# V rows stored by position, the first attention pass reordered, and all seventeen shared units ahead of the routed tiles

### What is the reference?

```python
h = concat([tok(x), txt(x_txt)], axis=1)             # [64, 68, 192]
h = h + attn(layernorm(h))
h = h + ffn(layernorm(h))

def attn(x):
    y, _ = fq_act(x @ fq_weight(w_qkv).T + b_qkv)    # min and max over all of q, k and v
    q, k, v = split_heads(y)                         # 12 heads of 16
    a, s = fq_act(q @ k.T * 16 ** -0.5)
    o, _ = fq_act(int_log_softmax(a, s) @ v)
    return fq_act(o @ fq_weight(w_proj).T + b_proj)[0]

def ffn(x):
    shared = relu(x @ w_fc_sh) ** 2 @ w_proj_sh
    scores = sigmoid(x @ router_w.T)
    idx = top_k(scores + balance_bias, 2)
    routed = sum over the two chosen experts e of
             weight_e * (relu(x @ w1[e]) ** 2 @ w2[e])
    return shared + routed
```

### What was edited?

V's DRAM array becomes [position, sequence, channel]; an image unit is stored in three transfers instead of one, and each of the four loads reads whole runs. The loads are issued between ScalarE's chunks 1 to 4 of the first attention pass instead of ahead of it. In that pass the last four positions are done first, with a semaphore of their own, the two parts of q and k are signalled one by one, and the loops over chunks on ScalarE, VectorE and GpSimd are written out instead of being hardware loops. The first loop has 29 steps instead of 30, with its last layer norm and last unit one step earlier; the subtraction that splits expert weights moves from GpSimd to VectorE. SHARED_FIRST goes from 10 to 17.

```diff
-SHARED_FIRST = 10
+SHARED_FIRST = 17
...
-        v_dram = nc.dram_tensor("v_rows", [B, N, C], F32, kind="Internal").ap()
+        v_dram = nc.dram_tensor("v_rows", [N, B, C], F32, kind="Internal").ap()
...
-        STEPS = 30
+        STEPS = 29
         (XSTEP: the last three x at step 25 instead of 26; UNITS_AT: unit 15 at step 27 instead of 28)
...
-                        sp.dma_start(v_dram[4 * t:4 * t + 4, NI:N, :], vst[:, e % 2, k, :])
+                        sp.dma_start(v_dram[NI:N, 4 * t:4 * t + 4, :].rearrange("n b c -> b n c"), vst[:, e % 2, k, :])
...
-                    sp.dma_start(v_dram[16 * q:16 * q + 16, 0:NI, :].rearrange("b (h w) c -> b h (w c)", w=GRID)[:, :, 3 * C * half:3 * C * (half + 1)],
-                                 vst[0:96, e % 2].rearrange("p w c -> p (w c)"))
+                    for w in range(3):
+                        sp.dma_start(v_dram[0:NI, 16 * q:16 * q + 16, :].rearrange("(h w) b c -> b h w c", w=GRID)[:, :, 3 * half + w, :],
+                                     vst[0:96, e % 2, w, :])
...
-            for q in range(4):
-                act.dma_start(yv[:, 16 * q:16 * q + 16, :], v_dram[16 * q:16 * q + 16].rearrange("b n c -> n b c")).then_inc(sem("v_in"), 16)
+            def load_v(q):
+                act.dma_start(yv[:, 16 * q:16 * q + 16, :], v_dram[:, 16 * q:16 * q + 16, :]).then_inc(sem("v_in"), 16)
...
-            def to_halves(c, par, half):
+            def to_halves(c):
                 wait(act, "qk_chunk", c - 1)
+                wait(act, "qk_whole", c - 1)
+                for k, (q, _, _, rows, _) in enumerate(QKPARTS):
+                    last = ident_(qt[rows, par, k, :, 2 * NQ:2 * NQ + NL], q[rows, b8, NQ:N], ...)
+                last.then_inc(sem("left_added"), 1)
                 for k, (q, kk, _, rows, krows) in enumerate(QKPARTS):
                     ...
-                                               (t[rows, :, 2 * NQ:2 * NQ + NL], q[rows, b8, NQ:N], rows, Q_INV),
-                last.then_inc(sem("q_added"), 1)
-            pipeline(act, [(to_halves, 0)], 8)
+                    last.then_inc(sem("q_added"), 1)
+            for c in range(8):
+                to_halves(c)
+                if 1 <= c < 5:
+                    load_v(c - 1)
...
-            def leftovers(c, par, half):
-                pool.wait_ge(sem("q_rounded"), c + 1)
+            for c in range(8):
+                pool.wait_ge(sem("left_whole"), c + 1)
...
+            def split_low(k):
+                dve.wait_ge(sem("w_high"), k + 1)
+                tt(wst[:, k % 2, 1, :], WCH[k], wst[:, k % 2, 0, :], ALU.subtract).then_inc(sem("w_low"), 1)
```

More of the change, by code:

```diff
@@ L210, in program @@
         bv_mask = R2[0:3, 16592:16594]
-        STEPS = 30
-        XSTEP = [k // 2 for k in range(16)] + [6 * q + 8 + w // 3 for q in range(3) for w in range(6)] + [23, 23, 23, 26, 26, 26]
-        UNITS_AT = {2: 0, 3: 1, 4: 2, 5: 3, 6: 4, 7: 5, 10: 8, 11: 9, 16: 10, 17: 11, 22: 12, 23: 13, 24: 6, 25: 14, 26: 7, 28: 15}
+        STEPS = 29
+        XSTEP = [k // 2 for k in range(16)] + [6 * q + 8 + w // 3 for q in range(3) for w in range(6)] + [23, 23, 23, 25, 25, 25]
+        UNITS_AT = {2: 0, 3: 1, 4: 2, 5: 3, 6: 4, 7: 5, 10: 8, 11: 9, 16: 10, 17: 11, 22: 12, 23: 13, 24: 6, 25: 14, 26: 7, 27: 15}
         UNIT_ORDER = [UNITS_AT[k] for k in sorted(UNITS_AT)]
@@ L245, in v_stores @@
         def v_stores(e):
-            return 16 * sum(2 if UNIT_ORDER[k] < 8 else 1 for k in range(e % 2, e, 2))
+            return 16 * sum(2 if UNIT_ORDER[k] < 8 else 3 for k in range(e % 2, e, 2))
         def item(e, i):
@@ L586, in store_v @@
                     for k, t in enumerate(unit_tiles(u)):
-                        sp.dma_start(v_dram[4 * t:4 * t + 4, NI:N, :], vst[:, e % 2, k, :]).then_inc(sem(f"v_saved{e % 2}"), 16)
+                        sp.dma_start(v_dram[NI:N, 4 * t:4 * t + 4, :].rearrange("n b c -> b n c"), vst[:, e % 2, k, :]).then_inc(sem(f"v_saved{e % 2}"), 16)
                 else:
                     q, half = divmod(u - 8, 2)
-                    sp.dma_start(v_dram[16 * q:16 * q + 16, 0:NI, :].rearrange("b (h w) c -> b h (w c)", w=GRID)[:, :, 3 * C * half:3 * C * (half + 1)],
-                                 vst[0:96, e % 2].rearrange("p w c -> p (w c)")).then_inc(sem(f"v_saved{e % 2}"), 16)
+                    for w in range(3):
+                        sp.dma_start(v_dram[0:NI, 16 * q:16 * q + 16, :].rearrange("(h w) b c -> b h w c", w=GRID)[:, :, 3 * half + w, :],
+                                     vst[0:96, e % 2, w, :]).then_inc(sem(f"v_saved{e % 2}"), 16)
             for s in range(STEPS + 1):
@@ L596, in _ @@
                     load_images(2 + s // 6)
-                if s - 1 in WSTEP:
-                    store_split(WSTEP.index(s - 1))
+                if s - 2 in WSTEP:
+                    store_split(WSTEP.index(s - 2))
                 if s in (7, 13, 19, 25):
@@ L606, in _ @@
                 sp.wait_ge(sem(f"v_saved{a}"), v_stores(16 + a))
+                sp.wait_ge(sem(f"w_stored{a}"), 16 * sum(WCH_DMAS[a::2]))
             barrier(sp, "sp")
@@ L616, in load_four @@
                 if par == 0:
+                    sp.wait_ge(sem("qk_whole"), half + 1)
                     sp.wait_ge(sem("qk_chunk"), half + 1)
@@ L641, in load_rest @@
                     sp.wait_ge(sem(f"st_qk{k}"), 24 * 48)
-                for a in range(2):
-                    sp.wait_ge(sem(f"w_stored{a}"), 16 * sum(WCH_DMAS[a::2]))
                 sp.dma_start(hf, h_dram.rearrange("(i p) c -> p i c", p=P)).then_inc(sem("hf"), 16)
@@ L718, in by_patch @@
                                  ximg[:, q % 2].rearrange("p c (r w v) -> p c r w v", w=GRID, v=PATCH)[:, :, :, wp, :]).then_inc(sem("by_patch"), 1)
-            def split_low(k):
-                pool.wait_ge(sem("w_high"), k + 1)
-                pool.tensor_tensor(wst[:, k % 2, 1, :], WCH[k], wst[:, k % 2, 0, :], ALU.subtract).then_inc(sem("w_low"), 1)
             by_patch(0)
@@ L728, in _ @@
                     by_patch(s + 2)
-                if s in WSTEP:
-                    split_low(WSTEP.index(s))
             reduce_pair(Q_MX, "q_minmax")
             barrier(pool, "pool")
-            def leftovers(c, par, half):
-                pool.wait_ge(sem("q_rounded"), c + 1)
+            for c in range(8):
+                pool.wait_ge(sem("left_whole"), c + 1)
                 for k, (_, _, QK, rows, _) in enumerate(QKPARTS):
@@ L739, in leftovers @@
                         wait(pool, "scored", 4 * c - 2)
-                    last = pool.tensor_tensor(QK[rows, bass.ds(c * 8, 8), 2 * NQ:3 * NQ].rearrange("p b (h i) -> p b h i", i=NL),
-                                              qt[rows, par, k, :, 2 * NQ:2 * NQ + NL].unsqueeze(2).to_broadcast([rows.stop, 8, 16, NL]),
+                    last = pool.tensor_tensor(QK[rows, c * 8:c * 8 + 8, 2 * NQ:3 * NQ].rearrange("p b (h i) -> p b h i", i=NL),
+                                              qt[rows, c % 2, k, :, 2 * NQ:2 * NQ + NL].unsqueeze(2).to_broadcast([rows.stop, 8, 16, NL]),
                                               headmask[rows, k, :].unsqueeze(1).unsqueeze(3).to_broadcast([rows.stop, 8, 16, NL]),
@@ L744, in leftovers @@
                 last.then_inc(sem("qk_chunk"), 1)
-            pipeline(pool, [(leftovers, 0)], 8)
             reduce_pair(A_MX, "a_minmax")
@@ L877, in _ @@
                     copy(rws[0], rwT).then_inc(sem("rw_high"), 1)
-                if s >= 1 and s - 1 in LN_STEP:
+                if s >= 1 and s - 1 in LN_STEP[:-1]:
                     roots(LN_STEP.index(s - 1))
@@ L892, in _ @@
                     act.wait_ge(sem("t_stored"), 16 * 16)
+                if s == LN_STEP[-1]:
+                    roots(len(LN_STEP) - 1)
                 if s in UNITS_AT:
@@ L895, in _ @@
             barrier(act, "act")
-            for q in range(4):
-                act.dma_start(yv[:, 16 * q:16 * q + 16, :], v_dram[16 * q:16 * q + 16].rearrange("b n c -> n b c")).then_inc(sem("v_in"), 16)
-            def to_halves(c, par, half):
+            def load_v(q):
+                act.dma_start(yv[:, 16 * q:16 * q + 16, :], v_dram[:, 16 * q:16 * q + 16, :]).then_inc(sem("v_in"), 16)
+            def to_halves(c):
+                par = c % 2
                 wait(act, "qk_chunk", c - 1)
-                b8 = bass.ds(c * 8, 8)
+                wait(act, "qk_whole", c - 1)
+                b8 = slice(c * 8, c * 8 + 8)
+                for k, (q, _, _, rows, _) in enumerate(QKPARTS):
+                    last = ident_(qt[rows, par, k, :, 2 * NQ:2 * NQ + NL], q[rows, b8, NQ:N], scale=sc[rows, Q_INV:Q_INV + 1], bias=sc[rows, T2:T2 + 1])
+                last.then_inc(sem("left_added"), 1)
                 for k, (q, kk, _, rows, krows) in enumerate(QKPARTS):
@@ L905, in to_halves @@
                                                (t[rows, :, NQ:2 * NQ], q[rows, b8, 0:NQ], rows, Q_OD),
```

(39 more changed lines are left out.)

### What does the profiler show before the change?

The page is one execution under the profiler, slowest core; times in us unless marked ns, Lnnn a source line. Parts: engine busy times, 40 slices in busy tenths (PEclk is TensorE's granted clock), DMA queues, the critical chain, the costliest instruction groups (busy, mean ns, idle before and its releaser), DMA issues.

```text
span 1038.4 us, 19846 instructions
## 1 busy us (share of the span) xinstructions
PE 629.9 (61%) x6470; PEld 465.8 (45%) x6470; DVE 692.8 (67%) x1768; ACT 506.5 (49%) x914; POOL 259.6 (25%) x251
## 2 busy tenths in 40 slices
PE   3699899777007771588888863222212599758561
PEld 2699677665004440254555542121111377546341
DVE  3446675678119998799999998984705375346265
ACT  3122576565054531488888874452401278447330
POOL 2122112230011110122322221007273400421455
PEclk9699898889555555555555555555555699879676
DMA  7952044332232220222222228102021325446244
GB/s 189 268 159 79 13 117 125 87 95 60 68 99 62 77 77 0 51 38 40 40 40 45 41 20 290 53 1 77 20 80 58 115 72 153 142 119 184 84 118 118
DMA packets 153695, 92.75 MB, mean 89 GB/s; under 512 B 88568, under 2 KB 145472, under 8 KB 153504
## 3 DMA queue, kind: packets, MB, share of 16 engines
q1 hardware_dynamic: 141408, 68.94, 25.6%
q0 software_dynamic: 7856, 19.68, 6.3%
q10 hardware_dynamic: 4368, 3.34, 1.1%
HBM read 45.62 MB, written 31.85 MB: 75 GB/s over the span
## 4 chain that ended last, share of the span: by engine, by line
PE 22%; DVE 21%; issue 16%; SPq 14%; another core or an unknown queue 11%; ACT 7%; ACTq 3%; DMA 2%; POOL 2%; DVEq 0%; POOLq 0%
PE ps L1757 17%; SPq L633 7%; ACT R L789 5%; ACTq L897 3%; DVE M L1340 2%; DVE M L1341 2%; SPq L612 2%; SPq L611 2%; SPq L613 2%; POOL R L782 1%; ACT R L792 1%; DVE R L1714 1%; DMA M<-R 1%; PE ps L2027 1%
## 5 line engine op out<-in xcount | busy, mean ns | idle before, releaser
L1757 PE MATMUL ps<-R 128*128 128x256 f16 (+9 forms) x2064 | 327.9, 311 | 90.5 <-issue 38.8
L1757 PEld LDWEIGHTS ps<-R 128*128 128x128 f16 (+5 forms) x2064 | 228.9, 132 | 161.5 <-issue 115.8
L789 ACT ACTIVATE R<-ps 128x768 f16<-128x768 f16 (+7 forms) x257 | 159.9, 650 | 168.9 <-remote 78.1
L1757 PE MATMUL ps<-M 32*128 32x68 bf16 (+4 forms) x1192 | 101.7, 245 | 123.0 <-DMA M<-R 88.4
L1757 PEld LDWEIGHTS ps<-M 32*128 32x128 bf16 (+3 forms) x1192 | 65.6, 116 | 175.3 <-issue 82.7
L792 ACT ACTIVATE R<-R,sc 128x512 f16<-128x512 f32 (+11 forms) x107 | 83.8, 838 | 117.1 <-POOL R L740 45.7
L782 POOL DMA_INDIRECT R<-y_by_tile,M x68 | 65.5, 963 | 147.9 <-DMA y_by_tile<-R 96.3
L754 POOL TENSOR_TENSOR R<-R,M 128x884 f32<-128x884 f32 x32 | 53.2, 1662 | 148.8 <-ACT M L935 148.8
L773 POOL DMA_INDIRECT x_by_expert<-R,M x68 | 66.2, 974 | 88.3 <-DVEq L1633 68.5
L789 ACT ACTIVATE R<-R 128x512 f16<-128x512 f32 (+4 forms) x121 | 64.0, 548 | 37.8 <-issue 17.7
L1757 PE MATMUL ps<-M,R 128*128 128x8 f16 (+3 forms) x358 | 40.7, 240 | 57.5 <-issue 25.9
(11 more groups left out here) (291 smaller groups left out, 1019.3 us busy)
## 6 DMA issues: line engine op xcount, KB each, us to landing
R<-x_by_expert SPq DMA_DIRECT2D x41, 192.0 KB
y_by_tile<-R SPq DMA_DIRECT2D x41, 192.0 KB
R<-in_x_dram SPq DMA_DIRECT2D x12, 576.0 KB, 8.7
M<-R SPq DMA_DIRECT2D x16, 260.0 KB, 2.3
M<-R SPq DMA_DIRECT2D x32, 130.0 KB, 2.1
R<-w_split SPq DMA_DIRECT2D x1, 4032.0 KB, 23.1
R<-v_rows ACTq DMA_DIRECT2D x4, 816.0 KB
R<-h_rows SPq DMA_DIRECT2D x1, 3264.0 KB, 14.1
```

What stands on the lines that cost most here:

```text
L789: return act.activation(out_, in_, ACT.Copy)
L1757: return pe.matmul(o, a, b, start=start, stop=stop, skip_group_check=True)
```

### How fast was the old version?

| | before |
|---|---|
| median of three runs | 1040.24 us |
| the profiled execution: its own time, its span | 1040.17 us, 1038.4 us |
| busy: TensorE (PE), VectorE (DVE), ScalarE (ACT), GpSimd (POOL) | 629.9, 692.8, 506.5, 259.6 us |
| chain that ended last, by engine | PE 22%, DVE 21%, issue 16%, SPq 14%, another core or an unknown queue 11%, ACT 7% |
| mean granted clock of TensorE, of full speed | 0.675 |

### Faster or slower?

The edit cost 0.88% of the run time.

| | before | after |
|---|---|---|
| median, 13 runs each | 1038.73 us (1035.15 to 1049.86) | 1049.19 us (1044.95 to 1054.09) |
| ratio to the kernel before, with its 95% interval | | 1.0088 [1.0058, 1.0118] |
| the profiled execution: its own time, its span | 1040.17 us, 1038.4 us | 1049.45 us, 1047.6 us |
| busy: PE, DVE, ACT, POOL | 629.9, 692.8, 506.5, 259.6 us | 615.1, 701.3, 506.2, 248.2 us |

The kernel became about 1% slower. The page of the kernel after: the span, the queue that carries V's loads (packets, MB, share of 16 engines' span), and the chain by engine.

What follows compares the result with a forecast made beforehand. It took ScalarE's queue, issuing V's loads after the first loop, and GpSimd's gathers at the kernel's end to decide. About -32 us ahead of the expert stage and +10 us in it gave -22 us: 1018 us, range 1004 to 1033.

Steps and rivals of the forecast that it cites:

- about 28 us of issue leave the chain: After the first loop's barrier: ScalarE's issues of V's four loads shrink and move behind other work, removing about 28 us.
- the shorter first loop: Ahead of the first attention pass: the first loop, made shorter, was estimated to save 3 us.
- the writing of 1,088 short rows per load: ScalarE's queue after the first loop: writing these rows was taken as why three issues held it 7.8, 10.7 and 9.9 us.
- The loads share the queues with the staging copies, which may cost 2 us: First attention pass: V's moved loads share queues with the staging copies, a possible cost of 2 us.
- The finer signals only shorten its start: First attention pass, held to be VectorE's (34.9 us busy of 35): finer signals shorten only its start, saving 3 us.
- +16 us for the seven units: Expert stage: seven shared units moved ahead of the routed tiles make those begin and end 16 us later.
- 6 us of them given back: Expert stage: late gathers wait for VectorE additions that the trailing units held up; 6 us of the delay comes back.
- +10 net: Expert stage: the delay from the seven shared units, less what comes back, adds 10 us.
- the other side: V's loads or three-fold image stores move their cost; about 4 of 32 us left, seven units cost full 16: 1052 us.

### Why was the prediction wrong?

**The main cause.** The change took V's loads off ScalarE's path and put them on the path of the staging copies, the transfers that bring q and k to TensorE. A load of 68 rows kept only about four of the sixteen transfer engines busy (0.27 of sixteen), at 80 to 90 GB/s, which makes some 10 us for each, in the old layout as in the new. With the loads in the middle of the first attention pass, the copies of its first chunks waited behind them: 49 us of the chain are three such waits, where the kernel before had one of 6.7 us, and the smallest copy landed after 12.9 us instead of 2.0. Cutting each load into 64 and 4 rows, with nothing else changed, took 23.5 us off the kernel after (1049.19 to 1025.66 us). The same cut in the kernel before, without any of the change, gave 1016.47 us.

**That about 28 us of issue leave the chain** was right: ScalarE's first chunk came 36.5 us earlier (293.35 to 256.81 us in the two traces), 29 us of it because the loads were no longer issued ahead of it; the four new issues held the queue for 0.25 to 0.52 us each. The other 7.5 us came before, where the shorter first loop was put at 3. That size is uncertain: the old loop's end lies at 260.7 and 264.3 us in two traces, and with the new one the first chunk starts between 255.2 and 259.2 us in four.

**The reason given, the writing of 1,088 short rows per load, was wrong in the main.** In the kernel before with only the cut, as many short rows took half the time (14.25 us instead of 28.97), and in the kernel before the first load, which had none ahead of it, held the queue for 0.52 us. The profile before had a row against it, which had been read for idleness only: during those 29 us the transfer engines were busy to 0.27 of sixteen at 80 GB/s, about four engines' worth. The Trainium skill ("DMA: Bandwidth & Descriptors", the section on why a DMA increments its semaphore by 16) says that a transfer uses the largest number of engines up to 16 that divides the slowest dimension of both sides; by that rule it is 4 for 68 rows and 16 for 64. The packets agree: 16 ends beyond the runs for four loads of 68 rows, 80 for four pairs of 64 and 4.

**"The loads share the queues with the staging copies, which may cost 2 us" is the step that failed.** It was priced as if loads with long runs were over at once. From ScalarE's first chunk to the rounding of V the pass took 102.2 us before and 142.9 us after, 40.8 us more. With the loads cut it took 121.1 us, 21.8 less; with GpSimd put back behind VectorE as well, 113.8 us. So the sharing cost at least 21.8 us where 2 were put down. About 12 of the 40.8 us remain; in those runs the chain still waited about 8 to 10 us three times for copies, but no run shows that this is all of the rest.

**"The finer signals only shorten its start" (3 us) had the wrong sign.** They let GpSimd start a chunk's last positions while VectorE rounds the rest, and VectorE is what bounds the pass behind its third chunk. Its two later rounding operations grew from 474 and 361 ns to 1270 and 1057 ns, 1.5 us a chunk; with the loads cut, making GpSimd wait again brought them back and took 8.3 us off (1025.66 to 1017.33 us). The Trainium skill ("SBUF — State Buffer", on SBUF's two separate sides) says that VectorE and GpSimd share a pair of ports, which one of them holds for a whole instruction while the other, if it needs the pair, waits. The trace fits that, since GpSimd's first operation, too, took 1.49 us there and 1.05 us alone; that it is these ports they wait for, no run shows.

**The expert stage was forecast well**: +16 us for the seven units, 6 us of them given back, +10 net. The first routed tile was stored 16.3 us later, the last gather was issued 9.1 us later, and putting ten units back took 8.9 us off the kernel after and left it level with the kernel before. What was given back is, as forecast, waiting for VectorE: behind the first gather it fell from 32.4 to 14.1 us, while the waiting for stored tiles rose from 21.6 to 33.4, 6.5 us less in sum.

The sum was -32 for all that lies ahead of the expert stage and +10 for that stage. It came out as about +1 (its first matmuls on the chain at 827.26 against 826.44 us) and +9. The stretch between the rounding of V and the expert stage, which the sum left alone, was 3.4 us shorter; no run shows why. The forecast also named the other side, that the loads only move their cost to the next wait, for 1052 us. On the loads that is what happened, and it was held for unlikely: "within 1%", where the kernel came out at 0.9% slower, had a chance of 0.14, and slower by more than that 0.04. Once the loads are cut, the rest of the change gains nothing: with GpSimd put back too the kernel took 1017.33 us, the kernel before with the cut 1016.47. The cut together with ten units ahead was not run.

### What carries over to other kernels?

An issuing queue that is held for microseconds may be waiting for the transfer ahead of it: read the busy share of the transfer engines beside it, and if it is a quarter of sixteen, look at the number of rows before moving or reshaping anything. A slow transfer that is moved off one engine's path lands on whatever else uses the same transfer engines; price it there with its whole duration. And work that is started earlier on GpSimd is not free for a VectorE that is full: here it cost 1.5 us in each chunk of about 11.

### What did the runs show of the hardware?

- The rate of a 68-row load did not depend on the length of its runs: 80 GB/s at 0.27 of sixteen engines with runs of 768 bytes (265 to 294 us before), 84 GB/s at 0.32 with runs of 12 KB and some copies beside them (320 to 330 us after), and 12.4 and 12.6% of the engines' time for all of V. With each load cut into 64 and 4 rows all sixteen were busy, at 192 GB/s and not four times the rate.
- A small transfer on another queue was held up by large ones that used only some of the engines: 34 KB took 12.9 us instead of 2.0 (medians of eight). With the large ones cut to use all engines, the three waits for copies on the chain fell from 49.1 to 26.6 us in sum.
- While GpSimd's last gathers run (1010 to 1040 us after), TensorE and ScalarE have nothing left and VectorE is busy for 9.3 us; 25 gathers take the 30 us, 1.2 us each, of which GpSimd is busy for 0.95 us.
- VectorE and GpSimd slowed each other: rounding 64 x 1024 took 1270 ns beside GpSimd's operation and 474 ns without it, and GpSimd's took 1.49 us instead of 1.05.
